# Attention and feed-forward joined in one block, with the second stage's first work placed in the last attention steps

**Profile.** The page is one execution under the profiler, slowest core; times in us unless marked ns, Lnnn a source line. Parts: engine busy times, 40 slices in busy tenths (PEclk is TensorE's granted clock), DMA queues, the critical chain, the costliest instruction groups (busy, mean ns, idle before and its releaser), DMA issues. The chain is left out here.

```text
span 1851.3 us, 24453 instructions
## 1 busy us (share of the span) xinstructions
PE 1795.0 (97%) x9232; PEld 1434.0 (77%) x9232; DVE 1344.4 (73%) x2067; ACT 1094.2 (59%) x1611; POOL 783.7 (42%) x608
## 2 busy tenths in 40 slices
PE   7789999999999999999999999977999999999999
PEld 6667777777777777777777777755888888888887
DVE  6577777777777777777777777657688778768855
ACT  5376676676676766766766666645445445444542
POOL 4244545544445455445455454441233233332332
PEclk9899999999999999999999999998999999999999
DMA  9600110311101311201211011032111211211101
GB/s 325 196 23 18 52 59 17 98 41 46 63 29 41 92 41 52 69 15 55 62 59 64 29 41 47 27 117 86 46 46 46 92 46 46 92 46 46 69 24 46
DMA packets 84229, 115.82 MB, mean 63 GB/s; under 512 B 24080, under 2 KB 32656, under 8 KB 84112
## 3 DMA queue, kind: packets, MB, share of 16 engines
q1 hardware_dynamic: 78464, 105.87, 17.5%
q10 hardware_dynamic: 5648, 8.39, 1.2%
HBM read 72.30 MB, written 41.94 MB: 62 GB/s over the span
## 5 line engine op out<-in xcount | busy, mean ns | idle before, releaser
L725 POOL TENSOR_TENSOR e_l<-e,e_h 128x512 fp32r<-128x512 f32 x256 | 325.3, 1293 | 600.9 <-ACT e_h L679 600.9
L779 DVE TENSOR_TENSOR res<-px,inv 64x512 f32<-64x512 f32 x128 | 89.0, 695 | 278.9 <-ACT inv L689 278.9
L50 PE MATMUL pq<-x_h,wq_h 128*128 128x512 f32 x512 | 215.8, 422 | 1.5 <-DVE x_l L763 1.4
L50 PE MATMUL py<-wo_h,o_h 128*128 128x512 f32 x500 | 201.5, 403 | 4.9 <-POOL o_l L729 4.9
L51 PE MATMUL pq<-x_l,wq_h 128*128 128x512 f32 x512 | 201.8, 394 | 0.0
L52 PE MATMUL pq<-x_h,wq_l 128*128 128x512 f32 x512 | 201.0, 393 | 0.0
L51 PE MATMUL py<-wo_l,o_h 128*128 128x512 f32 x500 | 198.6, 397 | 0.0
L52 PE MATMUL py<-wo_h,o_l 128*128 128x512 f32 x500 | 198.5, 397 | 0.0
L686 ACT ACTIVATE inv<-px 64x512 f32<-64x512 f32 x128 | 75.9, 593 | 184.7 <-PE px L597 184.7
L729 POOL TENSOR_TENSOR o_l<-o,o_h 128x512 fp32r<-128x512 f32 x128 | 166.3, 1300 | 4.5 <-ACT o_h L693 4.5
L774 DVE TENSOR_REDUCE nmax<-pg 128x8 fp32r<-128x1024 f32 x128 | 157.0, 1226 | 5.3 <-PE pg L559 1.5
(11 more groups left out here) (189 smaller groups left out, 4631.3 us busy)
## 6 DMA issues: line engine op xcount, KB each, us to landing
rows<-in_x_dram SPq DMA_DIRECT2D x16, 1024.0 KB, 5.8
xr<-in_x_dram SPq DMA_DIRECT2D x64, 256.0 KB, 2.9
x_scratch<-xr SPq DMA_DIRECT2D x64, 256.0 KB, 2.0
out_dram<-res SPq DMA_DIRECT2D x15, 1024.0 KB, 5.1
x<-x_scratch SPq DMA_DIRECT2D x12, 1024.0 KB, 7.6
rows<-x_scratch SPq DMA_DIRECT2D x4, 1024.0 KB, 7.5
wraw<-in_L_xattn_Wk_dram SPq DMA_DIRECT2D x2, 1024.0 KB, 9.5
wraw<-in_L_xattn_Wv_dram SPq DMA_DIRECT2D x2, 1024.0 KB, 9.3
```

The lines of the kernel that those rows point to most:

```text
L50: nc.tensor.matmul(out, w_h, x_h, start=first, stop=False)
L725: nc.gpsimd.tensor_tensor(e_l[:, h, :], e32[:, h, :], e_h[:, h, :], ALU.subtract).then_inc(el_done, 1)
L779: nc.vector.tensor_tensor(res0[DH:P, :], px[DH:P, 0, :], inv0[DH:P, :], ALU.mult)
```

**Old kernel.**

| What | Value |
|---|---|
| median of 3 runs | 1852.74 us (1852.06 to 1854.19) |
| the profiled execution: its own time, its span | 1853.04 us, 1851.3 us |
| PE busy | 1795.0 us, 97% of the span |
| DVE, ACT, POOL busy | 1344.4, 1094.2, 783.7 us |
| wraw loads of W_k, W_r, W_v at the end of attention, 1 MB each, issue to landing | 8.2, 10.3, 12.5 us |
| x_scratch<-xr, 256 KB, issue to landing, median | 2.0 us |

**Reference program.**

```python
x = x + attention(layernorm(x), ctx, ctx, mask, Wq, bq, Wk, bk, Wv, bv, Wo, bo)   # x 4x2048x512, ctx 4x128x512, 16 heads of 64
h = layernorm(x)
prev = h shifted by one row within each batch (the first row is 0)
r = sigmoid((mu_r * h + (1 - mu_r) * prev) @ W_r.T)
k = square(relu((mu_k * h + (1 - mu_k) * prev) @ W_k.T))
out = x + r * (k @ W_v.T)                                    # all weights 512x512, fp32
```

**Patch.** part3 is no longer a block of its own: it gives each engine a few functions, which part2 calls, and allocates its tensors over tensors of part2 and its banks from those of part2. W_k and W_r are transposed and split in attention steps 125 to 128 (weights_at), W_v after the W_k matmuls of feed-forward step 0. The first rows are loaded in step 118, their statistics taken in step 125, and they are normalised from step 126 on. The last half tile's output goes pair by pair, each over four row blocks in four banks; the transposes of the normalised rows lie between the pairs. The next two row loads are issued before the last x1 stores, and VectorE waits for these stores before the r mixes.

```diff
-        y_banks_last = [py[:, :], pq[:, :], psc[:, 0, :], psc[:, 1, :]]
+        y_banks_last = [psc[:, 0, :], psc[:, 1, :], pq[:, :], py[:, :]]
+        ffn = part3(nc, t, d, ctx, at, pt=[pg[:, 1, :], pg[:, 0, :], psc[:, 0, :], psc[:, 1, :]],
+                    pr=[pq[:, :], py[:, :], px[:, 0, :], px[:, 1, :]],
+                    wbanks=[pq[:, :], pg[:, 0, :], pg[:, 1, :]] * 2 + [pq[:, :], pg[:, 0, :]] + [pg[:, 1, :], pg[:, 0, :]] * 2)
+        weights_at = {UNITS - 3: (0,), UNITS - 2: (1, 2, 3), UNITS - 1: (4, 5, 6), UNITS: (7,)}
...
+                    if s == UNITS - PAIRS - 2:
+                        sp.wait_ge(xt_done, DC * TILES)
+                        load_first_rows()
+                    if s == UNITS - PAIRS:
+                        sp.wait_ge(q_mm, UNITS - PAIRS)
+                        load_weight(0)
+                        load_weight(2)
                     if s == UNITS - AHEAD:
...
                         sp.wait_ge(q_mm, UNITS)
...
+                        load_weight(1)
+                sp.wait_ge(y_mm, UNITS)
+                load_next_rows()
                 for j in range(TT):
                     store_x1(UNITS - TT + j)
...
+                def output_last(c8, j):
+                    T = TILES - 1
+                    w = slice(j * P, (j + 1) * P)
+                    pe.wait_ge(ol_done, PAIRS * T + c8 + 1)
+                    last = split_passes(nc, y_banks_last[j], o_h[:, c8, w], o_l[:, c8, w],
+                                        t["wo_h"][:, c8, :], t["wo_l"][:, c8, :], c8 == TT, c8 == PAIRS - 1)
+                    if c8 == PAIRS - 1:
+                        last.then_inc(y_mm, 1)
...
+                    for n in weights_at.get(s, ()):
+                        if n == 0:
+                            pe.wait_ge(ql_done, UNITS)
+                        if n == 1:
+                            pe.wait_ge(max_done, UNITS)
+                            pe.wait_ge(maxt_done, UNITS // GROUP)
+                        weight(n)
...
                 for j in range(TT):
-                    output(UNITS - TT + j, y_banks_last[j])
+                    if j == TT - 2:
+                        pe.wait_ge(ffn["wl_done"], 7)
+                    if j == TT - 1:
+                        for c in range(2):
+                            ffn_transposes(0, c)
+                        pe.wait_ge(x1_done, UNITS - TT)
+                    output_last(TT, j)
+                for j in range(TT):
+                    output_last(TT + 1, j)
+                for c in range(2, DC):
+                    ffn_transposes(0, c)
+                for c8 in range(TT + 2, PAIRS):
+                    for j in range(TT):
+                        output_last(c8, j)
+                pe.wait_ge(x1_done, UNITS)
+                rest()
...
+                normalise_at = {UNITS - 2: (0,), UNITS - 1: (1,), UNITS: (2, 3)}
...
+                    if s == UNITS:
+                        for j in normalise_at[s]:
+                            ffn_normalise(0, 0, j)
+                        weight_hi(7)
...
+                xt_copy(0)
                 nc.scalar.preload_act_table_set("sigmoid_and_others")
+                rest()
...
+                dve.wait_ge(pv_mm, UNITS)
+                ffn_mixes(0, 0)
                 for j in range(TT):
                     residual(UNITS - TT + j, y_banks_last[j])
...
+                for j in range(TT):
+                    dve.wait_ge(x1_out[j], 16 * TILES)
+                rest()
...
+            if n == 0:
+                for w in range(2 * DC, 3 * DC):
+                    weight(w)
...
+        def rest():
+            act.sem_inc(rl_done, 2)
+            mix_hi(0, 0)
+            mix_hi(0, 1)
+            steps(act, step)
...
+            mixes(0, 1)
+            statistics(1, 1)
+            rstd_newton(1)
+            steps(dve, step)
```

More of the change, by code:

```diff
@@ L16 @@
+import math
 import numpy as np
@@ L369, in in_wraw, with here @@
             return nc.alloc_sbuf_tensor_at(name, shape, F32R, offset=t["wraw_at"] + third * 4 * DC * D)
+        def here():
+            return -(-nc.sbuf_base // 32) * 32
         def both_types(name, name_r, shape):
-            at = -(-nc.sbuf_base // 32) * 32
+            at = here()
             return sb(name, shape), nc.alloc_sbuf_tensor_at(name_r, shape, F32R, offset=at)
+        at = {"wq": t["wq_at"], "wo": t["wq_at"] + 8 * DC * HD, "wraw": t["wraw_at"], "k": here()}
         k_h, k_l = sb("k_h", [P, PAIRS, KEYS], F32R), sb("k_l", [P, PAIRS, KEYS], F32R)
+        pick = sb("pick", [P, GROUP, KEYS], F32R)
+        at["v"] = here()
         v1_h = sb("v1_h", [P, PAIRS, 2, P], F32R)
         vz_l = sb("vz_l", [P, PAIRS, 2, P], F32R)
-        pick = sb("pick", [P, GROUP, KEYS], F32R)
         ident = t["ident"]
@@ L384, in part2 @@
         x_h = in_wraw("x_h", 0, [P, 2, DC, TOK])
+        at["x_l1"] = here()
         x_l = [in_wraw("x_l0", 2, [P, DC, TOK]), sb("x_l1", [P, DC, TOK], F32R)]
+        at["q"] = here()
         q_h, q_l = sb("q_h", [P, QRING, TOK], F32R), sb("q_l", [P, QRING, TOK], F32R)
@@ L389, in part2 @@
         inv0, res0 = sb("inv0", [P, TOK]), sb("res0", [P, TOK])
+        at["o"] = here()
         o32, o_l = both_types("o32", "o_l", [P, PAIRS, TOK])
@@ L393, in part2 @@
         ident_r = sb("ident_r", [P, P], F32R)
+        at["xr"] = here()
         xr = sb("xr", [P, TT, D])
+        at["free"] = here()
         statistics, rsqrt_seed, rstd_newton, normalise = norm_stages(nc, t)
@@ L480, in store_x1 @@
                     sp.dma_start(x1_t[T][:, j, :], xr[:, j, :]).then_inc(x1_out[j], 16)
+                load_first_rows, load_weight, load_next_rows, rest = ffn["sync"](sp)
                 for half in range(2):
@@ L511, in _ @@
                         load_v(b, 1)
+                    if s == UNITS - PAIRS - 2:
[5 more added lines that the diff above has]
+                        load_weight(2)
                     if s == UNITS - AHEAD:
-                        sp.wait_ge(g_mm, UNITS)
                         sp.wait_ge(q_mm, UNITS)
[L515 to L520, removed]
+                        load_weight(1)
+                sp.wait_ge(y_mm, UNITS)
+                load_next_rows()
                 for j in range(TT):
@@ L610, in output @@
                         last.then_inc(y_mm, 1)
+                def output_last(c8, j):
[6 more added lines that the diff above has]
+                        last.then_inc(y_mm, 1)
+                weight, ffn_transposes, rest = ffn["tensor"](pe)
                 for c in range(DC):
@@ L693, in o_hi @@
                     nc.scalar.activation(o_h[:, s % PAIRS, :], o32[:, s % PAIRS, :], ACT.Identity).then_inc(oh_done, 1)
+                weight_hi, ffn_normalise, xt_copy, rest = ffn["scalar"](act)
+                normalise_at = {UNITS - 2: (0,), UNITS - 1: (1,), UNITS: (2, 3)}
                 for c in range(DC):
@@ L717, in _ @@
                         max_hi(g)
+                    if s < UNITS:
+                        for n in weights_at.get(s, ()):
+                            weight_hi(n)
+                        for j in normalise_at.get(s, ()):
+                            ffn_normalise(0, 0, j)
+                xt_copy(0)
                 nc.scalar.preload_act_table_set("sigmoid_and_others")
+                rest()
             @block.gpsimd
@@ L733, in add_bo @@
                     nc.gpsimd.tensor_tensor(xr[:, j, :], xr[:, j, :], t["bo_row"][:, :], ALU.add).then_inc(xb_done, 1)
+                rsqrt_seed_ffn, rest = ffn["gpsimd"](pool)
                 for m, value in ((v1_h, 1.0), (vz_l, 0.0)):
@@ L747, in _ @@
                         add_bo(output_of(nxt)[0], output_of(nxt)[2])
+                    if s == UNITS - 3:
+                        rsqrt_seed_ffn(0)
+                rest()
             @block.vector
@@ L797, in residual @@
                     nc.vector.tensor_tensor(xr[:, j, :], y, xr[:, j, :], ALU.add).then_inc(x1_done, 1)
+                ffn_statistics, ffn_newton, weight_lo, keep_last, ffn_mixes, rest = ffn["vector"](dve)
                 for c in range(DC):
@@ L802, in _ @@
                     T, p = place(s)
+                    if s == UNITS - 3:
+                        ffn_statistics(0, 0)
+                    if s == UNITS - 2:
+                        ffn_newton(0)
+                    if s == UNITS:
+                        dve.wait_ge(s_mm, UNITS)
+                        keep_last(0, True)
                     if p in (PAIRS - 2, PAIRS - 1) and T + 2 < TILES:
@@ L817, in _ @@
                         residual(i, py[:, :])
+                    for n in weights_at.get(s, ()):
+                        weight_lo(n)
+                dve.wait_ge(pv_mm, UNITS)
+                ffn_mixes(0, 0)
                 for j in range(TT):
                     residual(UNITS - TT + j, y_banks_last[j])
[L822 to L875, removed]
[L876 to L1155 removed]
@@ new lines, in _, with part3, sem, put @@
+                for j in range(TT):
```

(316 more changed lines are left out.)

234 lines of the change are left out of this document (removed).

**Outcome.** New time over old: 0.9966, so close to no change.

The changed kernel takes 1846.7 us (median of 8 runs, 1844.25 to 1850.17) against 1853.26 us before, a ratio of 0.9966 with a 95% interval of 0.9955 to 0.9977. It is 6.6 us faster; 20 us were forecast. The profiled execution took 1846.57 us, with a span of 1844.8 us.

What follows compares the result with a forecast made beforehand. TensorE was taken to set the time on both sides of the seam, but not in it. First W_k matmul 26 us earlier, part given back in step 0, leaving 20 us at W_r: likeliest 1833 us, range 1826 to 1842.

Steps and rivals of the forecast that it cites:

- the right sign: Whole kernel: chances of 0.96 for faster, 0.02 for within 0.2% and 0.02 for slower.
- The steps that failed: Between attention and feed-forward: first W_k matmul 26 us earlier, then part of that given back in step 0.
- What TensorE does at the seam: TensorE between attention and feed-forward: 24 us without matmuls; the wait for the block and most of this chain go.
- The first W_k matmul: Start of feed-forward on TensorE: expected near 1253 instead of 1279.47, 26 us earlier.
- the work put into the last attention steps: Last attention steps: the added work meets TensorE busy for 31.4 of 40 us, charged 1 to 3 us.
- The payback in step 0: Feed-forward step 0: part of the 26 us is given back, W_r matmuls begin about 1274, a gain of 20 us.
- idle time before the third W_k group: Step 0 on TensorE: the group waits for the first relu, behind r mixes and x1 stores, some 5 to 7 us.
- W_v's transposes: Step 0 on TensorE: placed between the W_k and W_r matmuls, they add 2 to 5 us there.
- the place of the third group: Step 0 on TensorE: the third W_k group waits until about 1262 to 1265.
- The clock: First matmuls behind each gap run at 0.63 us against 0.39; the idle time is partly paid again in clock.
- The far side of the seam: Behind the first W_r matmuls: every step is bound by TensorE, so the 20 us gain reaches the end.
- The forecast's own way to a slower kernel: Stores land behind loads and last attention steps lengthen some 8 us each: 24 us used up, about 1858 us; slower 0.02.

**Why the forecast had the right sign and three times the gain.**

**The main cause.** The gain is 6.6 us and not 20 mainly because of a wait of VectorE that costs 8.3 us. It waits for the last four x1 stores before it does the r mixes of step 0, while these stores stand behind two 1 MB row loads issued just ahead of them and take 8.1 us to land. The relus stand behind the r mixes, and TensorE's third and fourth group of W_k matmuls behind the relus. With that wait alone moved to where the buffer is first rewritten, the kernel took 1838.25 us, 8.3 us less than the changed kernel and 14.6 us less than the kernel before, by the ratios. It doesn't explain all that is missing from 20 us, as the forecast had charged part of this wait. The remaining 5 us or so lie ahead of the first W_k matmul.

**The steps that failed, both on size.** The forecast let the first W_k matmul come 26 us earlier and gave back 6 us in step 0. Counted from the transpose of the row maxima in attention step 125 (1217.41 before, 1219.48 after), it came 20.4 us earlier, and 13.7 us were given back.

**What TensorE does at the seam: right.** The forecast said that the block change, weight transposes and row preparation before the first W_k matmul would mostly vanish. Counted from that row, the matmul moved from 62.06 to 41.61 us.

**The first W_k matmul: too early by 6 us.** 1253 was forecast and 1261.09 measured; 2.07 us of this lie ahead of that row of step 125. The rest has two sources. One is the work put into the last attention steps, for which 1 to 3 us were charged. With the preparation of W_k and W_r left out, the first W_k matmul came 4.6 us sooner, 0.6 of it was lost again in step 0, and the kernel took 1842.72 us. The intervals of the timed runs overlap, so the size rests on the traces. Part of it can be seen: TensorE waits 2.17 us for the split of the eighth weight group before its row transposes may overwrite the bank, and the nine output matmuls behind it run at 0.63 us or near it. The other source is a chain that the estimate left out, and no run tests it. ScalarE makes the first mk_h at 1253.65 although the mix was begun at 1246.85: the copies of the last transposed rows (a wait of 4.89 us) and a table load of 1.28 us stand before it. VectorE does the k mixes behind it and the four residuals behind these, and TensorE waits 3.83 us for the residuals after its last output matmul. This wait is there in every kernel with the change, 3.83 to 3.85 us.

**The payback in step 0: the right mechanism, the wrong sum.** The forecast named the chain (stores behind loads, r mixes behind the stores, relus behind the mixes). From the first W_k to the first W_r matmul it expected 21 us, 6.4 more than the 14.58 before; 28.25 were measured, 13.7 more. Its single terms were nearer than their sum. It gave 5 to 7 us of idle time before the third W_k group, and 6.14 were measured; 2 to 5 us for W_v's transposes, and 4.4 were measured. These two alone make 7 to 12 us and not 6.4. The slip is in the place of the third group: 1262 to 1265 is 9 to 12 us behind the first W_k matmul, but the first two groups take 8.15 us (1261.09 to 1269.24) before any wait, so that 5 to 7 us of idle time put it 13 to 15 us behind. It was 14.29 us. Two terms were missing: a second wait of 1.57 us before the fourth group, and some 2 us of slow matmuls, which the forecast named without a price. The waits for the relus (7.7, against 0.4 before), the transposes (4.4) and the slow matmuls (2.0) make up the 13.7 us.

**Where these waits come from.** The forecast gave no time for the stores. They took 8.1 us, and VectorE waited 8.83 us. With them issued ahead of the loads they took 2.2, VectorE waited 3.41 us, and the kernel took 1841.44 us, though only 2.7 us of its gain over the changed kernel show in the seam. The Trainium skill, DMA: Bandwidth & Descriptors, section "Queues, rings and completion order", says that each DMA engine takes the descriptors of a ring in ring order; by that rule a store issued behind the loads is begun behind them, and the two landing times agree. The second wait has another cause: behind the r mixes VectorE also does the statistics and Newton steps of the second rows, and ScalarE has to normalise a block of these between its first and second relu. That held ScalarE for 4.70 us and the second relu until 1281.41. With that work put ahead of the wait only 1.7 us came back in the trace, since the stores still held the first relu.

**The clock, charged only loosely.** In the changed kernel TensorE works at the lower of its two levels for a while behind the waits of 2.17, 3.83 and 6.14 us (0.63 us a matmul), and behind those of 1.57 and 2.39 us it does not (0.39 us). In the row of windows for 1261 to 1289 us the granted clock is 0.78, where it was 0.80 from 1279 to 1294 us before:

```profile
1261.00:1289.00 28.00, 17.82 (x61) 13.50 (x62) 16.02 (x33) 10.89 (x18) 1.03 (x1) 0.78 0.35 123
```

A matmul of the third W_k group starts 0.43 us after the one before it, at 1.2 GHz, and one of the fourth 0.23 us, at 2.4 GHz. Ten slow ones at 0.20 us extra make some 2 us, on top of the 6.14 us wait that came before them. With VectorE's wait moved away, the third group ran fast and these 2 us came back with the 6.5 us of waits. The Trainium skill, TensorE: Matmul & The Clock Gate, section "Wait — 56ns, not 53.3ns?", gives 426.7 and 215.7 ns from start to start for 512 columns; the first agrees with the 0.43 us here, the second is a little under the 0.23 us.

**W_v's transposes: right.** 2 to 5 us were forecast between the W_k and the W_r matmuls; from 1284.91 to 1289.34 it is 4.4 us, 2.39 of them a wait for the split of the first of these groups.

**The far side of the seam: right.** The first W_r matmul moved by 4.7 us and the span fell by 6.5 us, so nothing gained was lost behind it. The other 1.8 us lie behind the seam, and no run shows why: from the first W_r matmul to the end it is 557.25 us before and 555.45 to 556.58 us in the five kernels with the change.

**Why not slower.** The forecast's own way to a slower kernel needed the placed attention work to add 8 us a step. With the preparation of W_k and W_r left out, 4.0 us came back in all.

**What to carry to other kernels.**

When two stages are joined, the wait that protects a reused buffer belongs directly ahead of the first write to that buffer. Put at the seam it also holds work that never touches the buffer, here for 8.3 us. Before such a wait is priced, look at what the same engine issued just before the transfer, and follow each engine's order on both sides: a relu that stands behind another stage's mixes waits for all that they wait for.

**What the runs showed of the hardware.**

- A 256 KB store took 8.1 us from issue to landing behind two 1 MB loads, and 2.2 us ahead of them. The two loads landed in 5.5 and 9.0 us ahead of the stores, and in 5.9 and 8.3 us behind them.
- The clock can take back half of what a shorter chain gives. W_k groups of twelve matmuls took 5.1 and 5.3 us behind waits of 6.14 us (changed kernel) and 3.65 us (stores issued first), and 2.9 and 3.0 us behind waits of 1.57 and 1.50 us. With the stores issued first, the second relu came 5.4 us sooner behind the first W_k matmul, but the wait before the fourth group grew to 3.65 us and the group ran slowly, so that 2.7 us were left at the first W_r matmul. The length of the wait alone doesn't settle it: behind a wait of 2.39 us for W_v's split, the first W_r matmuls took 0.39 us in the changed kernel and 0.63 us in the one with VectorE's wait moved.
